# A kernel of four chained layers: the work ahead of its first step put in another order

### What does this kernel compute?

```python
def L0(hidden, W1, b1, v, kind):                 # pooling
    scores = tanh(hidden @ W1 + b1) @ v          # [B, S]
    mask = (l <= j, l >= j, l != j)[kind]        # by batch
    p = softmax(where(mask, scores[:, None, :], -1e30))
    return (p @ hidden) / mask.sum(-1)
def L1(x, cat): return x @ W[cat] + b[cat]
def L2(x, e):                                    # F = 1024, LoRA ranks 16 + 16, ALPHA = 2
    h = relu(x @ wi.T + 2 * (x @ a.T) @ b.T + 2 * (x @ ea[e].T) @ eb[e].T)
    return h @ wo.T + (the same two corrections with the wo factors)
def L3(y): return zX * lap_x(y) + zY * lap_y(y) + zR * y * (1 - y)
x = x + L0(x); x = x + L1(x); x = x + L2(x); x = x + L3(x)
```

### Which lines change?

The first pair's logits are multiplied from the float32 row maxima with a float32 selector, no longer from their bfloat16 parts, so `m3` is made once only, for the other batches. Projections 1 to 3 stand at later places of TensorE's program, and 3 + 12 zero matmuls stand around the first scores, ahead of which 18 instead of 12 run. The load of b1v goes to ScalarE's queue; the loads of the LoRA factors go ahead of xT(2). The first two folds use the rb banks. Scans, joins and splits for the later batches move within step 0, and read the score rows from a copy in SBUF. The long parts of the diff:

```diff
+
+        def fold_bank(n, i):
+
+            return rb[i % 2] if isinstance(n, int) and n == 0 and i < 2 else tb_[:, i % 2, :]
...
             load_xT(0)
             sp.dma_start(w1[:, :, :], w1_d).then_inc(s["ld_w1"], 16)
             load_xT(1)
-            sp.dma_start(b1v[:, :], b1v_d).then_inc(s["ld_w1"], 16)
             sp.dma_start(ids[:, :], ids_d).then_inc(s["ld_ids"], 16)
             load_xn(0, 0)
+            for raw, common_d in ((la_raw, la_common_d), (lb_raw, lb_common_d)):
+                sp.dma_start(raw[0:4 * RC, :], common_d).then_inc(s["ld_common"], 16)
+            sp.wait_ge(s["ld_ids"], 16)
+            load_lora(0)
+            load_mask(0)
             load_xT(2)
             load_xT(3)
-            sp.wait_ge(s["ld_ids"], 16)
-            load_mask(0)
+            load_wc(0, 0)
+            sp.dma_start(wi[:, :, :], wi_d).then_inc(s["ld_wi"], 16)
+            sp.dma_start(wo[:, :, :], wo_d).then_inc(s["ld_wo"], 16)
             load_xT(4)
             load_xT(5)
-            load_wc(0, 0)
-            for raw, common_d in ((la_raw, la_common_d), (lb_raw, lb_common_d)):
-                sp.dma_start(raw[0:4 * RC, :], common_d).then_inc(s["ld_common"], 16)
-            load_lora(0)
-            sp.dma_start(wi[:, :, :], wi_d).then_inc(s["ld_wi"], 16)
             load_xT(6)
+            load_xn(1, 1)
             load_xT(7)
-            sp.dma_start(wo[:, :, :], wo_d).then_inc(s["ld_wo"], 16)
             for b in range(1, B):
...
+            def spread_blocks():
+
+                pe.wait_ge(s["srow_step"], 3)
+                blocks = rowmax[0][:, S:S + J]
+                for b in GROUPS[0]:
+                    pe.matmul(tb_[:, 0, b * J:(b + 1) * J], sel_f[:, b, :], blocks, start=True, stop=True)
+                pe.matmul(tb_[:, 0, B * J:(B + 1) * J], sel_f[:, 2, :], blocks, start=True, stop=True).then_inc(s["spread_mm"], 1)
+
+            def spread_rows():
+
+                pe.matmul(tb_[:, 1, :], sel_f[:, 2, :], rowmax[0][:, 0:S], start=True, stop=True).then_inc(s["spread_mm"], 1)
+
...
-                if isinstance(n, int) and n in (0, 2):
-                    pe.wait_ge(s["e_in_done"], group(n) + 1)
-                    pe.wait_ge(s["sel_done"], group(n) + 1)
                 if isinstance(n, int) and n < 2:
-                    pe.wait_ge(*((s["diag_rest"], 16 * (B - 1)) if n else (s["diag_first"], 16)))
-                if isinstance(n, int) and n == 0:
-                    pe.wait_ge(s["m3_done"], 1)
-                    pe.wait_ge(s["mid_placed"], 1)
-                pe.matmul(xb[1][:, :], sel[:, ds(n, 1), :].rearrange("p o m -> p (o m)"), m3[group(n)][:, 0:S],
-                          start=True, stop=False)
+                    if n == 0:
+                        pe.wait_ge(s["rowmax_done"], 1)
+                        pe.wait_ge(s["sel_f_done"], 4)
+                        pe.wait_ge(s["diag_first"], 16)
+                    else:
+                        pe.wait_ge(s["diag_rest"], 16 * (B - 1))
+                    pe.matmul(xb[1][:, :], sel_f[:, n, :], rowmax[0][:, 0:S], start=True, stop=False)
+                else:
+                    if isinstance(n, int) and n == 2:
+                        pe.wait_ge(s["e_in_done"], 2)
+                        pe.wait_ge(s["sel_done"], 1)
+                    pe.matmul(xb[1][:, :], sel[:, ds(n, 1), :].rearrange("p o m -> p (o m)"), m3[:, 0:S], start=True, stop=False)
                 pe.matmul(xb[1][:, :], cb[:, CB_ID:CB_ID + P], diagmask[:, ds(n, 1), :].broadcast_to([P, J, P]),
                           start=False, stop=True).then_inc(s["logit_mm"], 1)
...
                 first = isinstance(n, int) and n == 0
-                if i in ((0, 1) if first else (NFOLD // 2, NFOLD // 2 + 1)):
+                if first and i < 2:
+                    pe.wait_ge(s["scol_done"], i + 1)
+                elif i in ((2, 3) if first else (NFOLD // 2, NFOLD // 2 + 1)):
                     pe.wait_ge(s["x1_lo_done"], n + 1)
                 else:
...
             pe.wait_ge(s["warm_zero"], 1)
-            keep_warm(12)
-            pe.wait_ge(s["ld_w1"], 32)
+            keep_warm(18)
+            pe.wait_ge(s["ld_w1"], 16)
             project(0)
+            keep_warm(3)
             score_rows(0)
             score(0)
+            keep_warm(12)
+            logits(0)
+            spread_blocks()
+            spread_rows()
+            carry_sums(0, 0)
             project(1)
-            spread_maxima(0)
-            project(2)
-            carry_sums(0, 0)
-            logits(0)
-            score(1)
             pool_block(0, 0)
             pool_block(0, 1)
-            project(3)
+            score(1)
+            fold(0, FOLDS[0])
             pool_block(0, 2)
             pool_block(0, 3)
-            score(2)
+            fold(0, FOLDS[1])
             for j in range(J):
                 turn(0, j)
-            score(3)
-            score_rows(1)
-            fold(0, FOLDS[0])
-            fold(0, FOLDS[1])
+            project(2)
             layer1(0)
             fold(0, FOLDS[2])
             fold(0, FOLDS[3])
+            score(2)
+            project(3)
 
             def step(b, slot):
                 n = b + 1
@@ -554,6 +569,8 @@
                 first = isinstance(b, int) and b == 0
                 hidden(b, 1)
                 if first:
+                    score(3)
+                    score_rows(1)
                     fold(0, FOLDS[4])
                     fold(0, FOLDS[5])
                 else:
@@ -563,15 +580,16 @@
                 logits(n)
                 if first:
                     hidden(b, 2)
+                    fold(b, FOLDS[6])
+                    fold(b, FOLDS[7])
+                    hidden(b, 3)
                     output(b, 0)
+                    output(b, 1)
                 else:
                     output(b, 0)
                     hidden(b, 2)
-                if first:
-                    fold(b, FOLDS[6])
-                    fold(b, FOLDS[7])
-                output(b, 1)
-                hidden(b, 3)
+                    output(b, 1)
+                    hidden(b, 3)
...
                 act.wait_ge(s["logit_mm"], n + 1)
+                if isinstance(n, int) and n == 0:
+                    act.wait_ge(s["scol_done"], 1)
...
+            def copy_rows():
+
+                act.wait_ge(s["turned"], 2)
+                act.activation(srow1[0:3 * Q, :], score_bank(1)[0:3 * Q, :], ACT.Copy).then_inc(s["srow_copied"], 1)
...
+            act.dma_start(b1v[:, :], b1v_d).then_inc(s["ld_b1v"], 16)
             act.dma_start(typeq_i[:, :], typeq_d).then_inc(s["ld_typeq"], 16)
...
-            act.wait_ge(s["ld_w1"], 32)
+            act.wait_ge(s["ld_b1v"], 16)
             tanh(0)
             split_h(0)
-            tanh(1)
             act.wait_ge(s["ld_cf"], 16)
-            place_mid(0)
+            act.wait_ge(s["ld_common"], 2 * 16)
+            round_lora(0, 0)
+            round_lora(0, 1)
+            exps(0)
             spread_e(0)
             spread_coef(0)
             round_carry(0)
-            exps(0)
             round_coef(0)
+            tanh(1)
+            split_wc(0)
+            split_w(0, 0)
+            split_x1(0)
+            split_w(0, 1)
             tanh(2)
-            split_wc(0)
-            act.wait_ge(s["ld_common"], 2 * 16)
-            round_lora(0, 0)
-            tanh(3)
-            round_lora(0, 1)
-            split_x1(0)
-            split_w(0, 0)
-            split_w(0, 1)
             bias_x2(0)
             split_w(0, 2)
             split_w(0, 3)
+            tanh(3)
             split_h(1)
             spread_e(1)
...
+            def row_sides(g):
+
+                return (rowbuf[g][rows, 0:S + 1], rowbuf[g][rows, S + 1:2 * S + 2], rowbuf[g][rows, 2 * S + 2:3 * S + 2],
+                        srow1[rows, :] if g else score_bank(0)[rows, :])
+
+            def scan_before(g):
+
+                before, behind, _, srow = row_sides(g)
                 link(v.memset(before[:, 0:1], -FAR / 2))
                 link(v.memset(behind[:, S:S + 1], -FAR / 2))
-                v.wait_ge(s["turned"], g + 1)
+                v.wait_ge(*((s["srow_copied"], 1) if g else (s["turned"], 1)))
                 v.tensor_tensor_scan(before[:, 1:S + 1], srow, caps[rows, 1:2].broadcast_to([3 * Q, S]), -3e38, ALU.max, ALU.min)\
                     .then_inc(s["srow_step"], 1)
+
+            def scan_behind(g):
+
+                _, behind, _, srow = row_sides(g)
                 v.tensor_tensor_scan(behind[:, 0:S][:, ::-1], srow[:, ::-1], caps[rows, 0:1].broadcast_to([3 * Q, S]), -3e38,
                                      ALU.max, ALU.min).then_inc(s["srow_step"], 1)
-                v.tensor_reduce(rowmax[rows, S:S + J], srow.rearrange("p (j t) -> p j t", j=J), mybir.AxisListType.X,
+
+            def block_maxima(g):
+
+                srow = row_sides(g)[3]
```

(179 more changed lines are left out.)

### Where does the old version spend its time?

One profiled execution on the slowest core, in us unless ns is written; L12 is line 12 of the kernel. 1 busy time (PEld: TensorE's weight loads), 2 busy tenths in 40 slices (PEclk: granted clock), 3 DMA queues, 4 the chain that ended last, 5 costly groups with the idle time before them and its releaser, 6 DMA issues.

```text
span 309.1 us, 4914 instructions
## 1 busy us (share of the span) xinstructions
PE 275.8 (89%) x1322; PEld 210.8 (68%) x1330; DVE 232.0 (75%) x362; ACT 173.2 (56%) x293; POOL 195.9 (63%) x157
## 2 busy tenths in 40 slices
PE   5876967889898999899989998999999999999960
PEld 1333555578676887788768876887788876888840
DVE  4672669796959975897679777977797869874366
ACT  1226354945585577746775568556945594465220
POOL 2221036586259955997399839993899469935632
PEclk9767799999999999999999999999999999999995
DMA  7799252030023016300830064006400530012023
GB/s 232 293 250 397 65 119 68 1 74 13 0 75 97 1 61 164 102 2 1 219 106 0 0 188 135 0 0 170 137 16 0 158 98 0 0 71 68 0 102 104
DMA packets 15923, 27.71 MB, mean 90 GB/s; under 512 B 4786, under 2 KB 9266, under 8 KB 15650
## 3 DMA queue, kind: packets, MB, share of 16 engines
q1 hardware_dynamic: 15186, 27.26, 29.6%
q10 hardware_dynamic: 720, 0.24, 0.3%
HBM read 19.10 MB, written 4.19 MB: 75 GB/s over the span
## 4 chain that ended last, share of the span: by engine, by line
PE 62%; DVE 18%; ACT 9%; issue 7%; DMA 2%; DVEq 1%; SPq 0%; ACTq 0%
PE rb L331 7%; PE rb L333 7%; PE rb L332 7%; PE ob L331 6%; PE ob L332 6%; PE ob L333 6%; PE xb L331 4%; PE xb L333 3%; PE xb L332 3%; DVE lb L966 3%; DVE w_sum L987 3%; ACT xb L630 3%; PE tb L473 3%; PE ob L342 2%; PE tb L447 2%
## 5 line engine op out<-in xcount | busy, mean ns | idle before, releaser
L699 ACT ACTIVATE hid_hi<-rb 128x512 fp32r<-128x512 f32 x64 | 38.1, 597 | 62.3 <-PE rb L333 62.2
L1167 POOL TENSOR_TENSOR wi_lo<-w_sum,wi_hi 128x512 fp32r<-128x512 f32 x32 | 40.8, 1295 | 45.5 <-ACT wi_hi L706 45.5
L993 DVE SCALAR_TENSOR_TENSOR hid_lo<-rb,hid_hi 128x512 fp32r<-128x512 f32 x64 | 43.8, 685 | 26.4 <-ACT hid_hi L699 26.3
L1167 POOL TENSOR_TENSOR wo_lo<-w_sum,wo_hi 128x512 fp32r<-128x512 f32 x32 | 48.2, 1527 | 24.1 <-ACT wo_hi L706 24.1
L331 PE MATMUL ob<-hid_hi,wo_hi 128*128 128x512 f32 x128 | 52.3, 408 | 1.7 <-DVE hid_lo L993 1.0
L331 PE MATMUL rb<-x_hi,wi_hi 128*128 128x512 f32 x128 | 50.3, 393 | 2.2 <-POOL wi_lo L1167 1.3
L332 PE MATMUL ob<-hid_lo,wo_hi 128*128 128x512 f32 x128 | 50.2, 392 | 0.0
L333 PE MATMUL ob<-hid_hi,wo_lo 128*128 128x512 f32 x128 | 50.0, 391 | 0.0
L332 PE MATMUL rb<-x_lo,wi_hi 128*128 128x512 f32 x128 | 50.0, 390 | 0.0
L333 PE MATMUL rb<-x_hi,wi_lo 128*128 128x512 f32 x128 | 49.9, 390 | 0.0
L331 PEld LDWEIGHTS ob<-hid_hi,wo_hi 128*128 128x128 f32 x128 | 24.1, 188 | 8.6 <-issue 2.7
(11 more groups left out here) (154 smaller groups left out, 553.5 us busy)
## 6 DMA issues: line engine op xcount, KB each, us to landing
scratch<-xT_dram SPq DMA_DIRECT2D x8, 512.0 KB, 6.3
xn<-xn_dram SPq DMA_DIRECT2D x8, 512.0 KB, 4.1
x_next<-x SPq DMA_DIRECT2D x16, 224.0 KB, 2.6
out_dram<-scratch SPq DMA_DIRECT2D x7, 512.0 KB, 2.6
la_raw<-la_expert_dram SPq DMA_DIRECT2D x8, 320.0 KB, 4.0
lb_raw<-lb_expert_dram SPq DMA_DIRECT2D x8, 320.0 KB, 5.0
wc_raw<-wc_dram SPq DMA_DIRECT2D x8, 256.0 KB, 2.6
wi<-wi_dram SPq DMA_DIRECT2D x1, 1024.0 KB, 8.7
```

The costliest lines, as they stand in the source:

```text
L699: act.activation(hid_hi[:, k % 2, :], rb[k % 2][:, :], ACT.Relu).then_inc(s["hid_hi_done"], 1)
L993: v.scalar_tensor_tensor(out=hid_lo[:, k % 2, :], in0=rb[k % 2][:, :], scalar=0.0, in1=hid_hi[:, k % 2, :].bitcast(F32), op0=ALU.max, op1= ...
L1167: pool.tensor_tensor(wfold(FOLDS[i], "lo"), w_sum[:, i % WS, :], wfold(FOLDS[i], "hi").bitcast(F32), ALU.subtract).then_inc(s["w_lo_done"], 1)
```

### What were the times without the change?

| | us |
|---|---|
| time, median of 3 (lowest, highest) | 312.47 (311.52, 313.99) |
| the profiled execution, its own time | 310.95 |
| the profiled execution, its span | 309.1 |
| TensorE (PE) busy | 275.8 (89%) |
| VectorE (DVE) busy | 232.0 (75%) |
| GpSimd (POOL) busy | 195.9 (63%) |
| ScalarE (ACT) busy | 173.2 (56%) |

### What did the forecast say?

TensorE was taken as almost never idle from about 63 us, with a chain through all engines ahead. Starting 8 earlier, less 1 back in step 0, gave 312.5 - 7 = 305.5; predicted 305.3 us, range 301.5 to 309.5.

### What happened to the run time?

The kernel now needs 1.5% more time.

| | before | after |
|---|---|---|
| time, median of 20 (lowest, highest), us | 311.50 (306.32, 315.85) | 314.05 (312.28, 316.95) |
| profiled execution: own time, span, us | 310.95, 309.1 | 313.05, 311.2 |
| first hidden matmul of batch 0, at | 46.25 | 38.70 |
| first fold of batch 1, at | 62.89 | 62.61 |
| from that fold to the end of the span | 246.2 | 248.6 |

The changed kernel is slower: ratio 1.0151, 95% interval 1.0112 to 1.0191. (The ratio compares the runs within 1.5% of each kernel's fastest, and the kernel before scatters further down, so the medians alone stand at 314.05 / 311.50 = 1.008.) The first hidden matmul starts 7.55 us earlier, and when batch 1's first fold starts, no more than 0.28 of that is left.

The account below looks back on a forecast made before the run.

Parts of the forecast that it names:

- The prologue would let the first hidden matmul start near 38.5, 8 earlier: Ahead of step 0: 7 saved up to pooling, another 2 to 3 to layer 1, about 2 back for project(3).
- Pooling was to start at 22.5: In the prologue: the first pooling matmul near 22.5 instead of 29.35, 7 saved.
- 17.5: In the prologue: exponentials near 17.5, without the bfloat16 split and project(2), but behind the LoRA rounding on ScalarE.
- the 2 to 3 expected: From pooling to layer 1: only project(3) and a LoRA split left on the path, weight additions join it; 2 to 3 saved.
- Step 0 would give 1 us back: In step 0: TensorE waits for last scores, two scans move before the LoRA split, the join moves later; 1 us lost.
- The way to a slower kernel that the prediction named: Late LoRA delays exponentials, slow zero matmuls precede logits, moved scans stretch step 0 by 6: 315 us; slower given 0.05.
- the join (1.45 and more): In step 0: the join, priced at 1.45 and more, moves into the busy second half; part of the 1 back.

### Why was the prediction wrong?

The main cause of the measured outcome: in step 0 four tiny VectorE operations (`reaction()`, on 128 x 8 elements) now run beside GpSimd's work. They took 5.26 us instead of 0.67, held back everything behind them on VectorE and left TensorE waiting for 3.39 us, and the clock granted behind that wait was 0.59 and 0.56. With GpSimd alone held back until those four were done, step 0 took 5.3 us less, and the kernel came out faster than the one before: ratio 0.9824 (0.9758 to 0.989), medians 308.25 against 310.75 us, where the change as made is slower (1.0151).

What brought GpSimd there is read from the diff and the traces; no run puts its old order back alone. The change moves its third and fourth weight split ahead of the low half of batch 1. Before, GpSimd stood waiting for ScalarE's half of batch 1 until 48.93, and the four were done by 47.92. Now it starts those splits at 38.49, 0.56 ahead of the first of the four. The earlier start of step 0 is not needed for it: with the first hidden matmul at 41.62 (scans moved) and 41.21 (wait filled) instead of 38.70, the four took 5.24 and 5.28 again.

- *The prologue would let the first hidden matmul start near 38.5, 8 earlier.* Right in size in the profiled execution: 38.70. Its terms were less good. Pooling was to start at 22.5 and started at 25.01, because two loads landed late. ScalarE waited 5.0 us for the expert's LoRA rows, and the exponentials, behind their rounding, ran at 20.29 instead of 17.5. The mask that the logits need was queued behind the same loads; TensorE waited 2.21 for it, and the logits ended at 18.91, so the exponentials could not have come at 17.5 even without the rounding. That was made up behind: pooling to layer 1 took 7.62 (25.01 to 32.63) instead of 12.23, more than the 2 to 3 expected. The start is also not steady. In four further executions with the same prologue it lay between 40.78 and 43.56, only 5.5 to 2.7 ahead of the kernel before: the projection ahead of pooling took 3.26 to 3.53 there instead of 1.94, and the mask wait was 2.8 to 4.3. That the profiled execution came so close to 38.5 is in part luck.
- *Step 0 would give 1 us back.* This is the step that failed. It was worked out from the last scores, the moved scans and the join, with no term for what GpSimd's moved work does to VectorE, nor for the clock behind a wait. From the first hidden matmul to batch 1's first fold it took 23.91 instead of 16.64, 7.27 more, and the rest of the kernel another 2.4 more (248.6 against 246.2). So -7.55 + 7.27 + 2.4 = +2.1, which is the difference of the spans, 311.2 and 309.1.
- *What the 7.27 is made of.* 2.66 is TensorE's longer wait for the scores behind the stretched operations (7.18 from the first hidden matmul to the transposes of the score rows, 4.52 with GpSimd held). Another 2.66 is the clock behind that wait: from the transposes to the fold it took 16.73, and 14.07 with GpSimd held. With the wait merely filled with zero matmuls the granted clock stayed at 1.00 instead of 0.59 and 0.56, and the same stretch took 14.06. The remaining 1.95 is the order of step 0. The two scans ahead of the LoRA split weigh most in it: moved into VectorE's idle time they gave 2.9 alone and 3.0 on top of GpSimd held. With both edits step 0 is 1.0 shorter than in the kernel before.
- *What the 2.4 behind the fold is.* The second wait, 3.34 for the LoRA split, was followed by a granted clock of 0.72 and 0.50. In the run with GpSimd held, with the same order on VectorE and the same wait of 3.34, it stayed at 1.00 over the same two stretches, and the rest took 246.2, as in the kernel before. So the 2.4 goes with the clock. The figure holds for this order only: with the scans moved the clock stayed at 1.00 there too, but the rest took 247.4.
- *The way to a slower kernel that the prediction named:* late LoRA loads, zero matmuls that run slow, and moved scans that stretch step 0 by 6. It gave 315, close to the measured 314.05, but that is luck. The loads did land late, yet the zero matmuls of the profiled execution ran at a granted clock of 1.00, and the scans are 3 of the loss. The larger part it did not see.
- *What could have been read.* The prediction took "the join (1.45 and more)" from the trace as a price. VectorE's timeline of the kernel before has the same operation twice:

```profile
16.47 0.69 DVE L902 TENSOR_TENSOR x<-x 96x512 f32<-96x512 f32 x1
...
51.63 1.45 DVE L902 TENSOR_TENSOR scratch<-scratch 96x512 f32<-96x512 f32 x1
```

  and GpSimd's has, over the second one and not over the first:

```profile
51.25 2.96 POOL L1167 TENSOR_TENSOR wo_lo<-w_sum,wo_hi 128x512 fp32r<-128x512 f32 x2
```

  The factor of two was a sign of the mechanism. Asking which VectorE operations the new order of GpSimd's program would bring under its splits would have found `reaction()`.

The Trainium skill states this rule in "SBUF — State Buffer", section "Who interferes with whom": a VectorE instruction with two SBUF inputs, or one in a two-port mode, contends with a GpSimd instruction that reads SBUF, and whichever started second blocks until the first has ended. The trace agrees: the last three of the four ended at 41.34, 43.66 and 44.42, within 0.04 us of the ends of the GpSimd operations beside them, 41.30, 43.62 and 44.38, and each had started second. Two of the four have only one tensor input and were blocked as well (1.22 and 0.73 us); no row shows in which mode they ran. By the same page an instruction with at most one SBUF input outside those modes does not contend; with GpSimd held and the scans moved, two weight additions (w_sum), which read PSUM and one SBUF tile, took 1.29 under GpSimd's work, against 1.28 in the kernel before with GpSimd idle.

### What carries over to other kernels?

When a change moves one engine's work in time, go through what runs beside it on the other engines, not only through what waits for it: here nothing that the four operations need was changed, and they became eight times as long. An operation whose time differs between two places of one trace is a question to settle before its price is used. Work that only prepares constants, like these four operations, should stand where the engine beside it is idle and nothing waits behind it. A wait that TensorE cannot lose can cost less when it is filled: here the stretch behind it took 14.06 us instead of 16.73, though the medians of the whole kernel do not show it ahead of the kernel before (311.22 against 310.75).

### What did the runs show that was not expected?

- A blocked operation shows as busy, not as idle: VectorE was busy for 3.90 of the 4.00 us from 40 to 44 with four operations on 128 x 8 elements, which take 0.67 in all by themselves. The views of waits name the engine behind it (`scol` on VectorE), never GpSimd.
- The price of such an operation is that of the neighbour, not of its size: 0.17 us became 2.27 beside a 2.35 us subtraction on GpSimd. GpSimd pays too: two wo_lo splits took 4.88 beside scans and LoRA splits on SBUF, and the two that were held until the four operations were done took 2.54.
- Equal waits of TensorE need not cost the same clock: 3.34 us idle was followed by 0.50 from 64 to 68 us in the changed kernel, and by 1.00 with GpSimd held, where the wait was also 3.34. 0.50 is the lower of the clock's two levels, 1.2 GHz, and 1.00 the upper, 2.4 GHz; why one wait was followed by the lower and the other not stays open.
